# The inner rows of every expert unit turned by two DMA transposes instead of one, each behind the engine that writes its half

## What was changed

The one transpose of `h_parts` becomes two, in shared units (`turn_h`) and in slots (`slot_tile` of SyncE). The transpose of the high half waits for ScalarE's copy, that of the low half for VectorE's subtraction; the wait for the buffer `ht` stands ahead of both. The semaphore counts of TensorE and ScalarE become those of two transfers, so that both still wait for the two halves.

```diff
                     def turn_h(n):
                         b = n % 2
+                        wait(sp, y_done, n - 1)
+                        sp.wait_ge(h_hi, n + 1)
+                        sp.dma_start_transpose(ht[b][:, 0], h_parts[:, 0]).then_inc(h_turned[b], 16)
                         sp.wait_ge(h_lo, n + 1)
-                        wait(sp, y_done, n - 1)
-                        sp.dma_start_transpose(ht[b].rearrange("p s c t -> p (s c) t"),
-                                               h_parts.rearrange("p s n -> p (s n)")).then_inc(h_turned[b], 16)
+                        sp.dma_start_transpose(ht[b][:, 1], h_parts[:, 1]).then_inc(h_turned[b], 16)
...
-                        sp.wait_ge(slot_h_lo, j + 1)
                         if j < 2:
                             sp.wait_ge(y_done, 2 * NT - 1 + j)
                         else:
                             sp.wait_ge(slot_y_done, j - 1)
-                        sp.dma_start_transpose(ht[u].rearrange("p s c t -> p (s c) t"),
-                                               h_parts.rearrange("p s n -> p (s n)")).then_inc(slot_h_turned[u], 16)
+                        sp.wait_ge(slot_h_hi, j + 1)
+                        sp.dma_start_transpose(ht[u][:, 0], h_parts[:, 0]).then_inc(slot_h_turned[u], 16)
+                        sp.wait_ge(slot_h_lo, j + 1)
+                        sp.dma_start_transpose(ht[u][:, 1], h_parts[:, 1]).then_inc(slot_h_turned[u], 16)
...
                     def unit_down(n, b):
                         t = n // 2
-                        pe.wait_ge(h_turned[b], (t + 1) * 16)
+                        pe.wait_ge(h_turned[b], (t + 1) * 32)
...
                     def slot_down(j, u, k):
                         e = pe.value_load(expert_of[0:1, bass.ds(j, 1)], min_val=0, max_val=E - 1)
-                        pe.wait_ge(slot_h_turned[u], (k + 1) * 16)
+                        pe.wait_ge(slot_h_turned[u], (k + 1) * 32)
...
                     def h_high(n, b):
                         act.wait_ge(h_ready, n + 1)
-                        wait(act, h_turned[1 - b], (n // 2 + b) * 16)
+                        wait(act, h_turned[1 - b], (n // 2 + b) * 32)
...
                         if early(j, 1):
-                            act.wait_ge(h_turned[1], NT * 16)
+                            act.wait_ge(h_turned[1], NT * 32)
                         else:
-                            wait(act, slot_h_turned[1 - u], (k + u) * 16)
+                            wait(act, slot_h_turned[1 - u], (k + u) * 32)
```

## What the kernel has to compute

```python
xn = _layernorm(x)
s  = attention(xn)                      # layer norm, q k v, causal softmax, o_proj, residual
# mixture of experts on the same rows
gates  = softmax(xf @ router_w.T);  topv, topi = top_k(gates, 2)    # scaled to sum 1
routed = sum over experts e of gate[:, e] * ((silu(xf @ wg[e]) * (xf @ wu[e])) @ wd[e])
shared = (silu(xf @ sg) * (xf @ su)) @ sd                           # 2 units of width 352
out = x + s * silu(routed + shared)
```

## The kernel as it stood

| | before |
|---|---|
| median of 3 runs | 1213.04 us (1211.6 to 1214.49) |
| profiled execution | 1211.51 us, span 1209.8 us |
| TensorE matmul busy | 1165.4 us, 96% of the span |
| VectorE, ScalarE, GpSimd busy | 49%, 37%, 30% of the span |
| mean granted TensorE clock | 0.992 |
| DMA | 208.27 MB, mean 172 GB/s |
| DMA transposes between SBUF buffers | 302, median 3.3 us from issue to landing |

### One profiled run, no edit

The page is one execution under the profiler, slowest core; times in us unless marked ns, Lnnn a source line. Parts: engine busy times, 40 slices in busy tenths (PEclk is TensorE's granted clock), DMA queues, the critical chain, the costliest instruction groups (busy, mean ns, idle before and its releaser), DMA issues. The chain is left out here.

```text
span 1209.8 us, 21540 instructions
## 1 busy us (share of the span) xinstructions
PE 1165.4 (96%) x6958; PEld 649.5 (54%) x6959; DVE 593.7 (49%) x1222; ACT 452.4 (37%) x822; POOL 368.1 (30%) x453
## 2 busy tenths in 40 slices
PE   7899999999999989999999999997999999999996
PEld 4455555556655545555555555553544544444443
DVE  6656555666459221111212121245767766766465
ACT  4443343434331222222222232323544643643542
POOL 2051122221010211212121222203653754654653
PEclk9999999999999999999999999998999999999999
DMA  9578988899634599777777777755276377366364
GB/s 332 180 177 200 218 208 216 196 206 224 154 73 82 127 224 231 189 179 179 178 180 176 181 173 185 172 119 183 79 196 187 108 180 198 107 140 174 114 155 106
DMA packets 332181, 208.27 MB, mean 172 GB/s; under 512 B 270528, under 2 KB 278728, under 8 KB 331728
## 3 DMA queue, kind: packets, MB, share of 16 engines
q1 hardware_dynamic: 321280, 171.97, 58.6%
q0 software_dynamic: 10800, 35.40, 10.9%
q10 hardware_dynamic: 32, 0.02, 0.0%
HBM read 96.88 MB, written 45.88 MB: 118 GB/s over the span
## 5 line engine op out<-in xcount | busy, mean ns | idle before, releaser
L459 PE MATMUL pair<-arena 128*128 (+1 forms) x3240 | 508.5, 314 | 3.6 <-DMA arena<-arena 3.6
L459 PEld LDWEIGHTS pair<-arena 128*128 128x128 f16 x3240 | 315.8, 98 | 182.6 <-issue 4.1
L466 PE MATMUL bank<-arena 128*128 (+1 forms) x1215 | 284.4, 379 | 5.6 <-DVE arena L210 2.6
L466 PEld LDWEIGHTS bank<-arena 128*128 128x128 f16 x1215 | 118.2, 98 | 132.8 <-DMA arena<-arena 4.4
L1327 DVE SCALAR_TENSOR_TENSOR arena<-pair,arena 128x352 f32<-128x352 f32 x71 | 37.3, 525 | 263.4 <-ACT arena L1246 263.4
L1584 PE MATMUL pair<-arena 128*128 128x512 f16 x672 | 153.6, 384 | 2.9 <-PEq L856 2.9
L1584 PEld LDWEIGHTS pair<-arena 128*128 128x128 f16 x672 | 66.4, 99 | 78.7 <-issue 6.7
L1246 ACT ACTIVATE arena<-pair 128x352 f32<-128x352 f32 x71 | 32.9, 463 | 202.2 <-PE pair L459 202.2
L1025 POOL COPY arena<-token_of 128x1 uint32 (+1 forms) x71 | 13.2, 186 | 312.2 <-DMA arena<-arena 256.7
L1612 PE MATMUL bank<-arena 128*128 128x512 f16 x432 | 98.6, 379 | 3.4 <-DMA arena<-arena 3.3
L1599 PE MATMUL pair<-arena 128*128 128x512 f16 (+3 forms) x576 | 98.9, 326 | 1.1 <-ACT arena L1656 1.1
(11 more groups left out here) (161 smaller groups left out, 1154.5 us busy)
## 6 DMA issues: line engine op xcount, KB each, us to landing
arena<-in_L_attn_x_dram SPq DMA_DIRECT2D x96, 256.0 KB, 3.5
slot_rows<-arena SPq DMA_DIRECT2D x71, 256.0 KB, 2.4
xn_rows<-arena SPq DMA_DIRECT2D x32, 256.0 KB, 2.6
shared_rows<-arena SPq DMA_DIRECT2D x32, 256.0 KB, 3.4
arena<-shared_rows SPq DMA_DIRECT2D x32, 256.0 KB, 3.0
out_dram<-arena SPq DMA_DIRECT2D x32, 256.0 KB, 2.6
arena<-in_L_ffn_wg_dram SPq DMA_DIRECT2D x32, 176.0 KB, 2.9
arena<-in_L_ffn_wu_dram SPq DMA_DIRECT2D x32, 176.0 KB, 3.1
```

What stands on the lines that cost most here:

```text
L459: last = pe.matmul(bank[:, 0:H], xt[:, a, c, :], weights(c, b, col), start=(c == 0 and i == 0), stop=(c == KC - 1 and i == 2))
L466: last = pe.matmul(bank[:, :], ht[:, a, c, :], weights(c, b), start=(start and c == 0 and i == 0), stop=(stop and c == HC - 1 and i == 2))
```

## Timing with the edit

The kernel now needs 0.96% more time.

| | before | after |
|---|---|---|
| median of 4 runs each | 1213.62 us | 1225.42 us (1222.46 to 1226.68) |
| ratio after / before | | 1.0096, 95% interval 1.0072 to 1.012 |
| span of the profiled execution | 1209.8 us | 1225.0 us |
| ScalarE's copy for shared unit 8 begins | 95.03 us | 96.79 us |
| ScalarE's copy for shared unit 46 begins | 311.40 us | 324.44 us |

The two spans differ by 15.2 us, somewhat more than the medians (11.8 us), as the profiled execution of the kernel after was the longest of its four (1226.68 us). In these two traces the kernel after is 1.76 us behind at the copy for shared unit 8 and 13.04 us behind at the copy for unit 46. Some 3 us of that come back in the last shared steps, and the slots begin 9.96 us later. Another 2.35 us come up to slot 13, and none in the next 57 slots.

What follows compares the result with a forecast made beforehand. The prediction took TensorE to bound the kernel in slots and shared units. It added about 5 us of later low halves in the shared units to 1213 us, nothing in the slots, for 1218 us, range 1210 to 1231 us.

Steps and rivals of the forecast that it cites:

- TensorE sets the pace in both stages, so nearly nothing can be won: Slots and shared units: TensorE busy for all of 600 to 700 us and 98.67 of 100 us, leaving almost no gain.
- TensorE waits 6.5 us for turns, in 11 places: Shared units, 100 to 470 us: matmuls and weight loads waited 2.1 + 4.4 us for turns, in 4 + 7 places.
- No change in the slots: Slots: no time gained or lost, since TensorE waits for nothing there.
- Issuing a half costs about as much as issuing a whole turn, some 1.2 us: SyncE's queue: a three-block half issues in about 1.2 us, so the low half leaves up to 1.2 us later.
- Where SyncE comes late, the head start of the high half is worth nothing, and half of the delay is hidden, 0.6 us left: Shared units, SyncE behind row turn and store: no early gain; smaller low half and traffic ahead leave 0.6 us delay.
- At 11 places, those at which TensorE waited, minus some slack: Shared units: 0.6 us at each of 11 places, 6.6 us, less slack elsewhere, about 5 us slower.
- The full 1.2 us at 11 places: Shared units: with none of the low half's delay hidden, 13 us slower, and further steps may join.
- The rival: the DMA queue's backlog sets the landing, so the head start wins 6.5 us: Shared units: backlog, not issue, sets landing; high half's early start ends 6.5 us of waits, 1207 us; faster given 0.13.

## Afterwards

### Why the prediction had the direction right and the size too small

The main cause is the added issue on SyncE's ordered queue in the shared steps. Splitting one DMA transpose of six blocks into two of three put a second issue of 1.19 to 1.26 us into the queue for each unit. In the shared steps SyncE's issues run nearly back to back between an even unit's turn and the odd unit's turn, and ScalarE's copy for the next even unit waits until the odd turn has landed. The period of a step there grew from 11.39 to 11.98 us over 19 steps, by 11.3 us in all; some 3 us of that came back before the slots, which begin 9.96 us later in the profiled executions. The median time grew by 11.8 us. With one unneeded block transposed ahead of each odd turn, and nothing split, the step grew to 11.99 us and the kernel took 1222.91 us, where before took 1214.33 us. So it takes no half transposes to lose the time, only one more transfer issued ahead of the turn.

- *TensorE sets the pace in both stages, so nearly nothing can be won.* That little could be won is right: TensorE was busy for 98.67 of 100 us among the shared units. But it was not alone at that pace. The loop through ScalarE's copy and the odd turn closed in 18 of those 19 steps already before the change, so whatever lengthened the loop lengthened the step.
- *TensorE waits 6.5 us for turns, in 11 places.* This adds up the waits of the matmuls (2.1 us, 4 places) and of the weight loads (4.4 us, 7 places), which stand side by side at the same turns. TensorE waited for 7 turns. After the change it waited for 11, and its matmuls stood idle 9.4 us for them.
- *No change in the slots.* Right within what was measured: with halves in the slots alone the kernel took 1.0007 times the time of before, with an interval of 0.9992 to 1.0023. From 600 to 700 us TensorE is busy for 100.00 us both before and after. In the profiled execution of the full change 2.35 us were lost up to slot 13; kernels with whole turns in the slots shifted there as well, so this is not shown to come from the halves.
- *Issuing a half costs about as much as issuing a whole turn, some 1.2 us.* Right: 1.19 to 1.26 us. One block took 1.13 us.
- *Where SyncE comes late, the head start of the high half is worth nothing, and half of the delay is hidden, 0.6 us left.* The first part is right. The size was met by luck: from the subtraction of an even unit on, a step lost 0.59 us, but as the remainder of other terms. The odd turn's low half left 4.62 us behind the row turn instead of 3.17, and the next copy started 1.05 us sooner after that issue. With halves in the odd units alone a step lost 0.30 us, not 0.6. The even unit's halves add to the sum, which the prediction left out: alone they cost 0.24 us a step (1217.43 us, 1.0023 times before). There SyncE was idle and the high half did leave early, but its issue outlasted the subtraction, and the low half left 0.74 us later than the whole turn had.
- *At 11 places, those at which TensorE waited, minus some slack.* This is the step that failed. The places at which TensorE waited before were not the right count. The 0.59 us fell on 19 steps, since ScalarE's copy had waited for turns 22 times in the same stretch before, 70.4 us in all: there the turn closed the loop, also where TensorE did not yet wait. That makes 11.3 us instead of 6.6. Slack did give some back, as the prediction said: of the 13.04 us that the copies were late behind these steps 9.96 us reached the slots, about twice the 5 us that were forecast. The full 1.2 us at 11 places, which the prediction gave as 13 us, lies near the measured 11.8 us, but a step lost 0.59 us and not 1.2, on 19 steps and not on 11.
- *The rival: the DMA queue's backlog sets the landing, so the head start wins 6.5 us.* There is something of the kind, since a whole turn issued behind a block landed 0.69 us sooner after its issue (3.33 for 4.02 us, up to the next copy). It hid 0.69 of 1.30 us of added issue there, and 1.05 of 1.45 us in the full change, but not all of it, and the time got longer.

The Trainium skill's page "DMA: Bandwidth & Descriptors", section "Issuing engines are not separate DMA queues", says that the sequencer's time to initiate a DMA is usually small relative to the DMA itself. For these transposes the trace differs: the issue of the low half took a median of 1.25 us, of 2.4 us from its start to the landing. The same page of the Trainium skill, section "Anatomy of one DMA — SWDGE (gpsimd) path", gives a DMA a nearly constant part of about 2 us, for GpSimd's path. On SyncE's queue this trace points roughly the same way: with half the bytes, the median landing was 2.4 us for the low half and 3.0 us for the high half, where the whole turn's was 2.8 us.

Not settled: how much of the loss is SyncE's time alone, and how much is that of one more transfer in the queue, since every kernel that adds the issue adds a transfer as well. The DMA engines' busy time fell from 709 to 695 us, and where an issue stands ahead of the odd turn the whole addition is in the turn's leaving and none in its landing, which speaks for SyncE's time.

### What to carry to other kernels

A split that lets the first half of a transfer leave early has something to win only where the issuing engine is idle at that moment and where the first half's issue is over before the second half is ready. Here the issue took 1.19 us and the second half was ready 0.56 us behind the first, so the second half left later even where SyncE had been idle. The consumers wait for both halves, so the later one counts, and the cost is a full issue for what stands behind it in the queue. Before adding an issue to an ordered queue, walk a whole period of that queue in the timeline and look for gaps; and count the steps in which any engine of the loop waits for it, not only those in which the busiest engine does.

### What the runs showed that was not expected

Issue time hardly depends on the size of a DMA transpose: 1.13 us for one block of 128x128, 1.19 and 1.25 for the halves of three, 1.22 for six and 1.24 for eight, where a plain transfer of 256 KB took 0.43 to 0.58 us when SyncE was not held up. Putting a store and a load (1.0 us of issue) behind the odd turn instead of ahead of it made the kernel 1.0063 times as long instead of shorter: VectorE's wait for the loaded rows, which stands ahead of a subtraction in its order, rose from 28.3 to 50.3 us between 90 and 330 us. In that order the split cost 19.1 us, where it cost 11.8 us in the old one.
